# A gated scan and ternary product: TensorE given unread matmuls in the drain

## The diff under test

A function puts `count` matmuls of 128 x 512 into the stream of TensorE. They read weights that have been in place since the start and write the bank AL, which nobody reads any more: the function waits until the last tile's AL has been read. It is called with 8 ahead of FF at beats 138 to 141, and with 8 ahead of XH at beats 133 to 139, 88 matmuls in all. Behind each call stand the old waits of FF and XH.

```diff
+            def idle_tail(count):
+
+
+                wait(pe, sig_done, TILES)
+                for _ in range(count):
+                    nc.tensor.matmul(AL[:, :], WBT[:, 0, 0, 0:P], WBT[:, 0, 0, :], start=True, stop=True)
+
...
             def beat(s):
                 t5, t9, t12, t14 = s - 5, s - 9, s - 12, s - 14
+                if s >= TILES + 10 and live(t14):
+                    idle_tail(8)
                 if live(t14):
                     wait(pe, final_done, t14 - 1)
...
                     project(AL, WaT, t5, (t5 // G) % 2, AL_done)
+                if s >= TILES + 5 and live(t12):
+                    idle_tail(8)
                 if live(t12):
                     wait(pe, q_done, t12)
                     pe.wait_ge(z_turned[t12 % 2], 16 * (t12 // 2 + 1))
```

## The computation

```python
def attn(x):                                   # x is already ln(x)
    xn = ln_w(x)
    alpha = sigmoid(xn @ W_alpha.T + b_alpha)
    u = xn @ W_B.T + b_B
    h = scan(h[t] = alpha[t] * h[t-1] + u[t])  # along the rows of a sequence
    return h @ W_C.T + b_C + D * x
def ffn(x):
    xh = x @ H                                 # Hadamard, 512 x 512
    xq = round_to_4_bits(xh)                   # one scale a row
    return xq @ ternary(weight).T              # one scale an output column
x = x + ln(attn(ln(x)))
x = x + ln(ffn(ln(x)))
```

## Where the time went without the edit

| what | before |
|---|---|
| median of 3 runs | 1270.69 us (1270.12 to 1276.01) |
| profiled execution | 1274.1 us, its span 1272.3 us |
| TensorE busy, whole span | 1196.1 us (94%) |
| VectorE, GpSimd, ScalarE busy | 1149.3, 1111.7, 1110.9 us |
| 1200 to 1210 us: TensorE busy, granted clock | 8.51 us, 1.00 |
| 1210 to 1220 us | 6.57 us, 0.77 |
| 1220 to 1230 us | 8.38 us, 0.88 |
| 1230 to 1240 us | 6.27 us, 0.66 |
| 1240 to 1250 us | 2.46 us, 0.81 |
| 1250 to 1260 us | 5.75 us, 0.50 |
| 1260 to 1272 us | 1.86 us, 0.50 |

### Its profile

How to read it: one execution, slowest core, us unless ns; L and a number is a source line. 1 busy time by engine, 2 the same in 40 slices (tenths; PEclk the granted TensorE clock), 3 DMA queues, 4 the chain that set the end, 5 groups by cost and what they waited for, 6 DMA issues and landing times.

```text
span 1272.3 us, 22325 instructions
## 1 busy us (share of the span) xinstructions
PE 1196.1 (94%) x6249; PEld 573.7 (45%) x6249; DVE 1149.3 (90%) x3129; ACT 1110.9 (87%) x1840; POOL 1111.7 (87%) x1249
## 2 busy tenths in 40 slices
PE   1998999999999999999999999999999999999963
PEld 1444444444444444444444444444444444444431
DVE  5677999999999999999999999999999999998886
ACT  4868999999999989999899999998999999898853
POOL 4788999899999989999999899999989999998862
PEclk8999999999999999999999999999999999999975
DMA  8355887788788877887887888888878877886443
GB/s 259 83 91 92 158 170 151 157 156 159 156 164 158 155 153 158 169 151 159 157 166 152 158 158 158 157 166 151 157 158 155 170 150 162 156 160 136 100 107 84
DMA packets 399020, 191.39 MB, mean 150 GB/s; under 512 B 347056, under 2 KB 347184, under 8 KB 398896
## 3 DMA queue, kind: packets, MB, share of 16 engines
q1 hardware_dynamic: 381488, 156.41, 59.4%
q0 software_dynamic: 17408, 33.56, 16.3%
HBM read 38.90 MB, written 33.55 MB: 57 GB/s over the span
## 4 chain that ended last, share of the span: by engine, by line
DVE 30%; POOL 25%; PE 25%; issue 10%; DMA 6%; ACT 2%; SPq 1%; POOLq 0%; DVEq 0%; ACTq 0%
PE AL L540 7%; PE UU L540 7%; PE YY L557 7%; POOL dx L846 4%; POOL rs L816 4%; DMA qT<-q 3%; POOL dx L853 3%; DVE FF L399 3%; POOL rs_y L861 3%; DVE st_f L416 3%; DVE YY L387 3%; PE FF L569 2%; DVE z L379 2%; DVE xt L453 2%; POOL WC_raw L842 2%
## 5 line engine op out<-in xcount | busy, mean ns | idle before, releaser
L557 PE MATMUL YY<-WCT,hT 128*128 128x512 f16 x1536 | 357.3, 383 | 0.0
L540 PE MATMUL AL<-nT,WaT 128*128 128x512 f16 x1536 | 352.4, 379 | 0.0
L540 PE MATMUL UU<-nT,WBT 128*128 128x512 f16 x1512 | 348.4, 380 | 3.0 <-DVE hf L370 1.9
L540 PEld LDWEIGHTS AL<-nT,WaT 128*128 128x128 f16 x1536 | 150.3, 98 | 181.2
L540 PEld LDWEIGHTS UU<-nT,WBT 128*128 128x128 f16 x1512 | 147.9, 98 | 182.3 <-issue 3.5
L816 POOL TENSOR_TENSOR rs<-ve,pw 128x4 f32<-128x4 f32 x142 | 169.5, 1194 | 58.0 <-DVE ve L446 51.0
L557 PEld LDWEIGHTS YY<-WCT,hT 128*128 128x128 f16 x1536 | 146.3, 99 | 155.2 <-issue 6.0
L857 POOL TENSOR_TENSOR hT<-hf,hT 128x512 f16<-128x512 f32 x128 | 178.9, 1398 | 7.8 <-ACT hT L721 7.8
L824 POOL TENSOR_TENSOR n<-n 128x512 f16<-128x512 f32 x128 | 173.7, 1357 | 13.2 <-ACT n L745 11.0
L846 POOL TENSOR_TENSOR dx<-dx,Dbc 128x512 f32<-128x512 f32 x128 | 163.0, 1273 | 0.0
L370 DVE TENSOR_TENSOR_SCAN hf<-al,hf,UU 128x512 f32<-128x512 f32 x120 | 152.5, 1271 | 0.1
(11 more groups left out here) (138 smaller groups left out, 2255.9 us busy)
## 6 DMA issues: line engine op xcount, KB each, us to landing
xt<-in_L_attn_x_dram SPq DMA_DIRECT2D x128, 256.0 KB, 3.3
dx<-bCb POOLq DMA_DIRECT2D x64, 512.0 KB, 5.6
out_dram<-ob SPq DMA_DIRECT2D x128, 256.0 KB, 3.4
nT<-n SPq DMA_TRANSPOSE x128, 3.1
zT<-z SPq DMA_TRANSPOSE x128, 3.4
qT<-q SPq DMA_TRANSPOSE x128, 4.2
hf<-in_L_attn_W_B_w_dram SPq DMA_DIRECT2D x4, 256.0 KB, 5.4
hf<-in_L_attn_W_alpha_w_dram SPq DMA_DIRECT2D x4, 256.0 KB, 6.0
```

The source lines that it names most:

```text
L540: last = nc.tensor.matmul(bk[:, :], WT[:, wh, c, (a % G) * P:(a % G + 1) * P], nT[:, i_par, nh, c, :], start=p == 0 and c == 0, stop=p == ...
L557: last = nc.tensor.matmul(YY[n % 2][:, :], hT[:, par, hh, c, i * P:(i + 1) * P], WCT[:, wh, c, :], start=c == 0 and hh == 0 and wh == 0, s ...
```

## Timing with the edit

New time over old: 0.9971, so close to no change.

| what | before | after |
|---|---|---|
| median, runs made side by side (20 each) | 1274.03 us | 1270.95 us |
| lowest to highest of these | 1270.12 to 1278.42 us | 1268.40 to 1274.87 us |
| profiled execution, its span | 1274.1 us, 1272.3 us | 1268.53 us, 1266.7 us |
| TensorE busy | 1196.1 us | 1205.8 us |
| mean granted clock of the span | 0.979 | 0.993 |

The ratio of the kernels is 0.9971, with a 95% interval of 0.9960 to 0.9981 (the two medians alone would give 0.9976). Of 1274.03 us that is 3.7 us less, 2.4 to 5.1.

The account below looks back on a forecast made before the run. TensorE was taken to bind at full clock until the last AL ends, then one chain of waits in the drain. A gain of 5.1 us less 1 us of loss left 4 us: 1266.5 us, between 1263.3 and 1270.8.

Parts of the forecast that it names:

- A gain of about 4 us: Whole kernel: 5.1 us taken off the chain of waits in the drain, with 1 us set for loss.
- The time, 1266.5 us with 1270.8 at most: Whole kernel: 1266.5 us predicted, between 1263.3 and 1270.8, with 0.73 given to within 0.5%.
- Both slow YY count, the later one up to VectorE's wait of 1.66 us: Drain: at full clock one YY falls from 3.64 to 2.59 us, 1.05; the later would give 2.1, but 1.66 counts.
- Four XH at 0.4 us each: Drain: XH falls from 1.01 us at half clock to 0.61 at full; four of them give 1.6.
- The last FF, 0.8 us: End of the drain: the last FF falls from 1.86 to about 0.86 us at full clock, counted as 0.8.
- Eight matmuls overrun the wait of 1.62 us by 0.1: Drain: eight matmuls cost 1.73 us at full clock, 0.1 over the 1.62 us wait; most waits are longer.
- A loss of 1 us, because the clock may fall in the wait of 4.43 us: Drain: some 2.7 us of that wait stay idle; if the clock falls, a fill takes over 3.4 us and is late.
- 5.1 us of gain: Drain: sum of both slow YY (1.05 and 1.66), four XH (1.6) and the last FF (0.8) at full clock.

Follow-up runs that it names:

- Run 20: Not a run's label: the text says the kernel before the change was run 20 times beside the changed one; its median was 1274.03 us.

## Review

### Why the prediction missed the time and had the gain

The main cause of the gain: the unread matmuls (the fills) keep TensorE at work in its waits for the transposes in the drain, which begins when the last AL ends; the granted clock stays at 1.00 until 1262 us where it was 0.50 to 0.88, and the products XH, YY and FF behind the waits run at full speed. The drain fell from 67.86 to 63.73 us, 4.13 us. With the same 88 instructions at 8 columns each the clock fell again and the drain took 68.37 us: it is the clock, shown by taking nothing but the work away. In all 30 executions of the changed kernel the mean granted clock of the span was 0.991 to 0.998, in 38 of the kernel before 0.978 to 0.986.

- *A gain of about 4 us* was forecast; the ratio 0.9971 says 3.7 us (2.4 to 5.1), and two pairs of traces 4.13 and 4.15 in the drain.
- *The time, 1266.5 us with 1270.8 at most, missed*: 1270.95 was measured. The mechanism held: the clock falls in the waits, and filled waits keep it up. The step that failed is the level that the gain was taken from, 1270.69 us, the median of three runs. Run 20 times beside the change, the kernel before took 1274.03 us, with 1270.12 to 1278.42 as its extremes. The three runs (1270.12 to 1276.01) and the profiled execution at 1274.1 us had shown that such a median could be 3 us off, and the range left no room for it. The spread lies ahead of the drain: in eight traces, with the same code up to there, XH of beat 132 started between 1202.97 and 1208.56 us, and of the two traces of the kernel before the second is 4.2 us longer and has that start 4.12 us later. What lengthens that stretch stays open.
- *Both slow YY count, the later one up to VectorE's wait of 1.66 us.* That rule was right to 0.1 us, and the later one gave 1.76. The earlier one was counted whole at 1.05; by the same rule VectorE's wait for it, 0.58 us, was about the bound, and it gave 0.68. The tenth in both is there because, with nothing to wait for, VectorE's read starts 0.18 us after the start of the instruction ahead of it, before that one's 0.27 us are over.
- *Four XH at 0.4 us each*: 1.6 was counted, 0.8 came. The two ahead of the slow YY feed the same wait of VectorE, which the YY had already used up; only those of beats 138 and 139 gave 0.40 and 0.41.
- *The last FF, 0.8 us*: 0.88. It needs the fills ahead of FF: without these alone it took 1.74 us, and the drain 64.58 us.
- *Eight matmuls overrun the wait of 1.62 us by 0.1.* They did not: 1.32 us of wait stayed behind them, since XH and YY ahead of it were together 1.45 us shorter.
- *A loss of 1 us, because the clock may fall in the wait of 4.43 us.* It didn't, in either trace of the changed kernel: 2.21 and 2.20 us of that wait stayed empty, where 2.7 was counted, at a clock of 1.00. But the doubt had ground: with fills only from beat 137 on, 2.71 us stayed empty there, the clock fell to 0.52, XH took 1.01 us and the fill behind it 3.01, and what stood behind that came late; 0.9 us was gained from there on in place of 1.7. The length of the wait alone does not part such cases: in that same trace the clock had fallen behind a wait of 2.33 us (XH 1.01 us) and held behind one of 3.05 (XH 0.61). What does part them stays open.

So the 4 us came out right partly because two errors cancelled: 5.1 us of gain was 1.0 too much, and the loss of 1 us did not come.

The Trainium skill, "TensorE: Matmul & The Clock Gate", section "HAM oscillation — how this bites in real kernels", describes matmul work that is shorter than the wait for its data, so that each piece starts slow. The trace of before agrees for the longer waits: 2.60 and 3.73 us stood ahead of XH of beats 134 and 136, and XH took 1.01 us and YY 3.83 and 4.90 behind them. Behind the 1.62 us ahead of XH of beat 135 both had full speed, 0.61 and 2.75 us.

### What to carry to other kernels

Where TensorE works in bursts between waits and a burst is on the chain of waits, matmuls that nobody reads can pay: eight at a time cost nothing here as long as they ended before the transpose landed, and all 88 gave 4.1 us of a 67.9 us drain. The bound for each product is, to 0.1 us here, the idle time of the engine that waits for it, and several slow products ahead of one wait share that bound. An effect of 0.3% is read from a stretch of the trace between two events that both kernels have; the times scattered by 8 us in the same kernel, and three of them are no level to predict from.

### What the runs showed of the hardware that was not expected

- Where the clock falls is not fixed by the program. The same code gave the YY of beat 133 4.44 us in one trace of the kernel before and 2.75 us in another, both behind a wait of 2.32 us. With fills only from beat 137 on that YY took 4.03 us, and the YY of beat 134 had full speed at 2.75 us. Not all these traces were taken on the same chip, so part of the difference may be the chip's. The Trainium skill, "TensorE: Matmul & The Clock Gate", section "Part 1: The HAM clock gate (the "warmup" mystery)", says that the number of slow matmuls at the start of one kernel differs from run to run; these traces show the like in a drain.
- Nor does the length of the wait alone decide it. In the trace with fills only from beat 137 on, XH of beat 133 came at half clock (1.01 us) behind a wait of 2.33 us, and XH and YY of beat 135 at full (0.61 and 2.75 us) behind one of 3.05.
- With the clock held up the drain repeats: its first part, up to the read of YY of beat 137, took 33.10 to 33.12 us in four traces of three kernels, against 34.03 to 36.08 us in the four without fills at work there (none, or those of 8 columns).
